# The last scatter columns of the edge sort in later stages, and another order of copies in the routed experts

## What was changed

The last 32 of the 1088 scatter columns leave the keys stage: 12 are issued in the context stage, which now comes ahead of the edges stage, and 20 in the edges stage. The wait for all scatters moves from GpSimd at the end of the keys stage to the sync engine ahead of the load of the sorted records. In the edges stage VectorE makes the picks ahead of its wait for that load. The records, places and later tables share one buffer. In the routed stage ScalarE and VectorE copy the hidden tile of turn j-1 ahead of the rows of turn j+1, and the routing factor is read one turn earlier.

```diff
 EARLY = 4
+LATE_C, LATE_E = 12, 20
 MID = float(N // 2)
...
+
+def scatter_columns(pool, A, T, S, lo, hi):
+
+    for c in range(lo, hi):
+        pool.indirect_dma_start(out=A["recs"][:, :], out_offset=bass.IndirectOffsetOnAxis(ap=T.place[:, c:c + 1], axis=0),
+                                in_=T.rec[:, c, :], in_offset=None).then_inc(S["scat"][c % 2], 16)
...
                     wait_apart(pool, S["pool_passed"], S["ring"], n + 1)
-                    for c in range(n * UNIT, (n + 1) * UNIT):
-
-                        pool.indirect_dma_start(out=A["recs"][:, :],
-                                                out_offset=bass.IndirectOffsetOnAxis(ap=T.place[:, c:c + 1], axis=0),
-                                                in_=T.rec[:, c, :], in_offset=None).then_inc(S["scat"][0], 16)
+                    scatter_columns(pool, A, T, S, n * UNIT, (n + 1) * UNIT)
...
             def _(sp):
+                for h in range(2):
+                    sp.wait_ge(S["scat"][h], 16 * ROWS // 2)
                 v = A["recs"].rearrange("(r c) w -> r c w", c=P)
...
                                         pattern=[[1, TILES]], channel_multiplier=-1).then_inc(S["consts"], 1)
+                scatter_columns(pool, A, T, S, ROWS - LATE_E, ROWS)
                 for i, (p, g) in enumerate(parts):
...
                 nc.vector.tensor_scalar(past[:, :], step_f[0:TILES, :], cum[:, 0:1], None, ALU.is_ge).then_inc(S["d_dv2"], 1)
-                dve.wait_ge(S["d_load"], 32)
-                for a in range(2):
-                    for p, g in parts:
-
-                        nc.vector.tensor_scalar(plane[p, a, g, :], raw[p, g, :, a], -MID, None, ALU.add).then_inc(S["d_plane"], 1)
                 dve.wait_ge(S["d_pe"], 2)
                 link(nc.vector.tensor_scalar(base[:, :], low[:, 0:ALL_STEPS], float(P), -MID, ALU.mult, ALU.add))
                 link(nc.vector.tensor_tensor(chunk[:, :], step_f[:, :], high[:, 0:ALL_STEPS], ALU.add))
                 link(nc.vector.tensor_scalar(chunk[:, :], chunk[:, :], 0.0, float(ROWS - 1), ALU.max, ALU.min))
                 link(nc.vector.tensor_scalar(tile_f[:, :], low[0:1, 0:ALL_STEPS], float(TILES - 1), None, ALU.min))
-                nc.vector.tensor_copy(T.tile_of[:, :], tile_f[:, :])
                 for g in range(GROUPS):
                     nc.vector.tensor_scalar(pick[:, g, :], chunk[:, :], float(g * P), pidx[:, 0:1], ALU.subtract,
                                             ALU.is_equal).then_inc(S["d_pick"], 1)
+                dve.wait_ge(S["d_load"], 32)
+                for a in range(2):
+                    for p, g in parts:
+
+                        nc.vector.tensor_scalar(plane[p, a, g, :], raw[p, g, :, a], -MID, None, ALU.add).then_inc(S["d_plane"], 1)
+                nc.vector.tensor_copy(T.tile_of[:, :], tile_f[:, :])
                 dstw = T.dst_w[:, :].rearrange("p (t x c) -> p t x c", x=2, c=STEPS)
...
                 power(1)
-                for c in range(EARLY * UNIT, ROWS):
-
-                    pool.indirect_dma_start(out=A["recs"][:, :],
-                                            out_offset=bass.IndirectOffsetOnAxis(ap=T.place[:, c:c + 1], axis=0),
-                                            in_=T.rec[:, c, :], in_offset=None).then_inc(S["scat"][c % 2], 16)
+                for c in range(EARLY * UNIT, ROWS - LATE_C - LATE_E):
+                    scatter_columns(pool, A, T, S, c, c + 1)
                     block_no, at = divmod(c - EARLY * UNIT - POWER_AT, PER_BLOCK)
                     if block_no >= 0 and at == 0:
                         power(block_no + 2)
-                for h in range(2):
-                    pool.wait_ge(S["scat"][h], 16 * (ROWS - EARLY * UNIT) // 2 + (16 * EARLY * UNIT if h == 0 else 0))
...
+            @block.gpsimd
+            def _(pool):
+                scatter_columns(pool, A, T, S, ROWS - LATE_C - LATE_E, ROWS - LATE_E)
+
...
         place = sb("place_f", [P, C])
-        node_i = sb("node_i", [P, C], I32)
+        node_i = T.src_t[:, 0:C]
         node = sb("node", [P, C])
-        slot_i = sb("slot_i", [P, SLOT_TILES], I32)
+        slot_i = T.src_t[:, C:C + SLOT_TILES]
         slot = sb("slot", [P, SLOT_TILES])
...
         ones_f = sb("ones_f", [1, P])
-        spot = sb("spot", [P, C], I32)
+        spot = T.src_t[:, C + SLOT_TILES:2 * C + SLOT_TILES]
         pads = sb("pads", [P, SLOT_TILES])
...
         part = sb("part_r", [P, 4])
-        pre = sb("pre", [P, 2, FF])
+        pre = T.src_t[:, 0:2 * FF].bitcast(F32).rearrange("p (u f) -> p u f", u=2)
         act_h = sb("act_h", [P, 2, FF])
...
-                    dve.wait_ge(S["s_up"], j + 1)
+                    dve.wait_ge(S["s_tr"], j + 1)
                     dve.wait_ge(S["s_ob"], j + 1)
...
                 rows_low(0, 0)
+                factor(0, 0, expert(0))
                 for j, it, u in four(dve):
                     if not (isinstance(j, int) and j < 2):
                         sums_out(j - 2, u + 2, expert(j - 2))
+                    if not (isinstance(j, int) and j == 0):
+                        h_low(j - 1, u + 3)
                     if not (isinstance(j, int) and j == LAST):
                         rows_low(j + 1, u + 1)
-                    if not (isinstance(j, int) and j == 0):
-                        h_low(j - 1, u + 3)
+                        factor(j + 1, u + 1, expert(j + 1))
                     e = expert(j)
                     bias(j, u, e)
-                    factor(j, u, e)
                 sums_out(LAST - 1, 2, expert(LAST - 1))
...
                 for j, it, u in four(act):
+                    if not (isinstance(j, int) and j == 0):
+                        h_high(j - 1, u + 3)
                     if not (isinstance(j, int) and j == LAST):
                         rows_high(j + 1, u + 1)
-                    if not (isinstance(j, int) and j == 0):
-                        h_high(j - 1, u + 3)
                     if not (isinstance(j, int) and j < 2):
...
         T.ksum = sb("ksum", [P, K])
-        with nc.sbuf_tensor("rec", [P, ROWS, 3], F32) as T.rec, nc.sbuf_tensor("place_i", [P, ROWS], I32) as T.place:
-            ranks_stage(nc, A, T, S)
-            keys_stage(nc, A, T, S)
+        hold = sb("hold", [P, 4 * ALL_STEPS])
+        T.rec = hold[:, 0:3 * ROWS].rearrange("p (c w) -> p c w", w=3)
+        T.place = hold[:, 3 * ROWS:4 * ROWS].bitcast(I32)
+        T.dst_w = hold[:, 0:2 * ALL_STEPS]
+        T.src_t = hold[:, 2 * ALL_STEPS:3 * ALL_STEPS].bitcast(I32)
+        T.tile_of = hold[0:1, 3 * ALL_STEPS:4 * ALL_STEPS].bitcast(I32)
+        ranks_stage(nc, A, T, S)
+        keys_stage(nc, A, T, S)
         nc.clear_and_free_semaphores(passing)
         nc.all_engine_barrier()
         for name in ("x_par x_bias p_far p_aux s_raw s_p x_out p_ring p_built p_inv p_hot p_mm s_par s_ob s_tr "
                      "s_rT s_up s_gelu s_pre s_down s_ht s_hT s_high s_low s_rTh s_hTh").split():
             S[name] = ctx.enter_context(nc.semaphore(name))
-        T.dst_w = sb("dst_w", [P, 2 * ALL_STEPS])
         T.w_1 = sb("w_1", [P, K, D])
         T.mix = sb("mix", [P, K, D])
         T.expert = sb("expert", [P, TILES, 2])
-        with nc.sbuf_tensor("src_t", [P, ALL_STEPS], I32) as T.src_t, nc.sbuf_tensor("tile_of", [1, ALL_STEPS], I32) as T.tile_of:
-            edges_stage(nc, A, T, S)
-            context_stage(nc, A, T, S)
-            with nc.sbuf_tensor("y", [P, TILES, D], F32) as T.y:
-                nodes_stage(nc, A, T, S)
-                shared_stage(nc, A, T, S)
+        context_stage(nc, A, T, S)
+        edges_stage(nc, A, T, S)
+        with nc.sbuf_tensor("y", [P, TILES, D], F32) as T.y:
+            nodes_stage(nc, A, T, S)
+            shared_stage(nc, A, T, S)
         T.expert_of = sb("expert_of", [1, SLOT_TILES], I32)
         T.changed = sb("changed", [1, SLOT_TILES], I32)
         T.ids = sb("ids", [P, SLOT_TILES, 2], I32)
```

## What the kernel has to compute

```python
xn = _layernorm(x)                                   # x: 8192 x 512, float32
x = x + gnn(xn, src, dst, edge_weight) + linear_attention(xn)
x = x + moe(_layernorm(x))
# gnn: h = xn @ weight.T ; out = segment_sum(vals[:, None] * h[col], row)   139264 edges, unsorted by row
# linear_attention: 8 heads; q softmax over the head's 64 columns, k softmax of elu(k)+1 over the nodes,
#   context = k^T v, out = (q context) @ w_proj + b_proj
# moe: 2 shared experts + top 2 of 8 routed experts, each D=512 -> F=256 -> D=512 with erf GELU
```

## Where the time went without the edit

| what | us |
|---|---|
| median of 3 runs (lowest, highest) | 4501.63 (4499.47, 4503.81) |
| the profiled execution | 4500.71 |
| its span | 4499.0 |
| TensorE busy | 3806.5 (85%) |
| VectorE busy | 2711.4 (60%) |
| GpSimd busy | 2615.3 (58%) |
| ScalarE busy | 642.2 (14%) |

### Profiler output for the unedited kernel

How to read it: one execution, slowest core, us unless ns; L and a number is a source line. 1 busy time by engine, 2 the same in 40 slices (tenths; PEclk the granted TensorE clock), 3 DMA queues, 4 the chain that set the end, 5 groups by cost and what they waited for, 6 DMA issues and landing times. The chain is left out here.

```text
span 4499.0 us, 58032 instructions
## 1 busy us (share of the span) xinstructions
PE 3806.5 (85%) x12105; PEld 1906.3 (42%) x12106; DVE 2711.4 (60%) x5579; ACT 642.2 (14%) x1116; POOL 2615.3 (58%) x2629
## 2 busy tenths in 40 slices
PE   5869999887888659888899889898799994888886
PEld 2114444444444333333333333333455552677775
DVE  7875544443444358787888878788444446755554
ACT  5002111111111110000000000000011111144443
POOL 0667777777777727777777777777000003166564
PEclk7559999899998879999999999999899997999999
DMA  0021111111111037777777777777211113177776
GB/s 17 5 67 39 48 58 29 39 48 29 57 29 54 24 88 229 221 227 226 227 225 223 229 224 226 224 223 226 75 61 56 61 59 124 39 131 123 124 125 99
DMA packets 262594, 521.55 MB, mean 116 GB/s; under 512 B 75047, under 2 KB 112679, under 8 KB 260110
## 3 DMA queue, kind: packets, MB, share of 16 engines
q0 software_dynamic: 157440, 375.68, 32.7%
q1 hardware_dynamic: 104974, 144.21, 9.4%
HBM read 414.60 MB, written 105.11 MB: 116 GB/s over the span
## 5 line engine op out<-in xcount | busy, mean ns | idle before, releaser
L872 POOL DMA_INDIRECT rows<-h_dram,idx x1152 | 1114.0, 967 | 377.1 <-issue 257.5
L959 PE MATMUL sums<-rows,onehot 128*128 128x512 f32 x2304 | 1124.7, 622 | 168.4 <-DMA rows<-h_dram,idx 99.3
L546 POOL DMA_INDIRECT recs_dram<-rec,place_i x960 | 936.8, 976 | 307.5 <-issue 307.4
L906 DVE TENSOR_TENSOR y<-y,sums 128x512 f32 x1152 | 792.0, 687 | 201.0 <-PE sums L959 84.9
L959 PEld LDWEIGHTS sums<-rows,onehot 128*128 128x128 f32 x2304 | 405.4, 193 | 871.6 <-DVE onehot L887 443.0
L887 DVE TENSOR_SCALAR onehot<-iota_f,dw 128x128 f32<-128x128 f32 x1157 | 414.7, 359 | 0.0
L1043 POOL TENSOR_TENSOR rstd<-mv,half 128x4 f32<-128x4 f32 x16 | 16.2, 1011 | 525.0 <-DVE mv L1064 525.0
L1468 POOL DMA_INDIRECT out<-w,ids x136 | 215.9, 1587 | 129.0 <-DMA out<-w,ids 86.2
L1050 ACT ACTIVATE pr<-logit 128x32 f32<-128x32 f32 x16 | 3.7, 229 | 1806.9 <-DVE logit L1094 1806.9
L1176 PE MATMUL up<-tT,w 128*128 128x512 f32 x512 | 253.0, 657 | 0.0
L1457 POOL DMA_INDIRECT dst_w<-yn_dram,ids x136 | 134.7, 990 | 198.4 <-DVE part_r L1503 87.4
(11 more groups left out here) (288 smaller groups left out, 4987.3 us busy)
## 6 DMA issues: line engine op xcount, KB each, us to landing
xin<-in_x SPq DMA_DIRECT2D x18, 1024.0 KB, 8.0
rows<-h_dram,idx POOLq DMA_INDIRECT x1152, 3.7
recs_dram<-rec,place_i POOLq DMA_INDIRECT x1088
qT_sb<-qT_dram SPq DMA_DIRECT2D x65, 256.0 KB, 4.0
xs<-in_x SPq DMA_DIRECT2D x65, 256.0 KB, 5.0
qT_dram<-qT SPq DMA_DIRECT2D x16, 1024.0 KB, 3.9
h_dram<-h_sb SPq DMA_DIRECT2D x16, 1024.0 KB, 5.4
yn_dram<-dst_w SPq DMA_DIRECT2D x64, 256.0 KB, 2.1
```

The lines of the kernel that those rows point to most:

```text
L546: pool.indirect_dma_start(out=A["recs"][:, :], out_offset=bass.IndirectOffsetOnAxis(ap=T.place[:, c:c + 1], axis=0), in_=T.rec[:, c, :], i ...
L872: pool.indirect_dma_start(out=rows[:, slot, :], out_offset=None, in_=A["h"][:, :], in_offset=bass.IndirectOffsetOnAxis(ap=idx[:, u, c:c + ...
L906: nc.vector.tensor_tensor(y[:, t, :], y[:, t, :], sums[:, s % ARING, :], ALU.add).then_inc(S["n_y"], 1)
L959: ins = nc.tensor.matmul(sums[:, s % ARING, :], onehot[:, s % ARING, :], rows[:, s % GRING, :], start=True, stop=True)
```

## Forecast, written ahead of the run

The prediction took GpSimd's scatters to set the keys stage's end alone, and TensorE to wait for the low half of hT in the routed stage. 4501.63 - 17 - 22 = 4462 us, range 4442 to 4482.

## Measured

The edit hardly moved the run time (-0.17%).

The kernel after takes 4494.15 us (median of 20 runs, 4487.65 to 4503.76), the kernel before 4501.98 us beside it; the ratio is 0.9983 with a 95% interval of 0.9977 to 0.999. That is 7.8 us, where 39 were forecast (17 and 22). The profiled execution took 4493.29 us, its span is 4491.1 us against 4499.0.

A forecast was written before the change was run, and what follows sets the result against it.

The forecast's parts named there:

- the stage part: Keys stage to nodes stage: scatters moved and stages reordered, nodes start near 1636 instead of 1653, a gain of 17 us.
- one more register load a turn and bias later, so I count 22: Routed stage, VectorE: the extra load each turn cuts the gain from up to 24 us to 22.
- The way to end slower: Routed stage: bias behind rows and factor delays GELU and transposes 0.3 us a turn, costing 41 us, 4526 us; slower 0.05.
- The gain of the copies: Routed stage: copying h ahead of the next rows ends TensorE's 0.175 us wait, up to 24 us over 136 turns.
- VectorE does set the end of the keys stage: End of keys stage: without the last 32 columns GpSimd finishes near 1537.7, so VectorE's 1542.3 sets the end.
- The 7.6 us between the last scatter and the next stage: Keys stage to context: drain and barriers take at most the same 7.6 us, so the context starts by 1549.9.
- The drain ahead of the load: Edges stage, ahead of the sorted records' load: an estimated 3 us, with the load starting near 1595.
- its 12 columns: Context stage: 12 scatter columns take 15.1 us, a little over the 13.6 us from context start to nodes.
- the matmuls of the tables: Edges stage: GpSimd's plane ended 12.0 us after the load's issue; with picks earlier, matmuls start near 1607 instead of 1610.70.
- the 20 columns in the edges stage: Edges stage: 20 scatter columns take 25.2 us while VectorE and TensorE build the step tables.
- the early factor frees rows which nothing waits for: Routed stage: reading the factor early frees gathered rows sooner, which nothing waits for; no gain counted.

## Review

### Why the prediction was wrong

**The main cause.** The forecast was a gain of 39 us, 17 from the moved scatters and the new order of stages (the stage part) and 22 from the routed stage (4501.63 less 39 is 4462.6, written as 4462); measured were 7.8. In the routed stage a turn is the work on one of 136 tiles of rows. The change makes VectorE read the expert's number into a register three times a turn instead of twice, and the third load stands between the short factor copy and the bias, where little hides it. With everything else of the change kept, sparing that load in three turns of four, and moving it ahead of the copy of the rows in the fourth, brought the kernel from 4494.15 to 4426.34 us. So the load in that place costs about 68 us, and it ate a gain that was larger than forecast, in the routed stage above all.

**The step that failed: "one more register load a turn and bias later, so I count 22".** The load was seen and priced at 2 us of 24 over 136 turns, 0.015 us each. It costs half a microsecond a turn (67.8 / 136). A hint was at hand: the chain of work that ended last in the kernel before has, between 4000 and 4100 us, pieces of 0.38 to 0.55 us in VectorE's queue at the line of the load. In the trace after, 0.83 us or more pass from the start of the factor to the start of the bias, of which the factor's own work is 0.15. The late bias makes GELU late and GELU the transposes of the hidden tile, for which TensorE waited 37.3 us in a stretch of 480 us with 109 turns; its weight loads for them, one step ahead of the matmuls, waited 56.7 us, 0.52 a turn. With the factor left behind the bias they waited 0.7 us in that stretch, and the two kernels differ by 70.2 us (4494.15 less 4423.98), 0.52 a turn too. The Trainium skill (DMA: Bandwidth & Descriptors, section "Latency and other measured facts") gives a tensor load a floor of about 600 ns. The trace differs for the tensor load here, which fetches the register's value: its own record takes 0.31 us in the median of 327 and 0.30 at least, and the rest of the 0.83 goes to register arithmetic (0.19) and the queue's other small instructions behind it.

**The way to end slower named the right chain, but the wrong link and too small a price.** The forecast named a late bias that delays GELU and the transposes as the strongest way to lose, at 41 us, and put it down to the bias standing behind the rows and the factor. The chain came about. But standing behind them costs next to nothing: with the load spared and that order kept, TensorE waits 4.3 us for GELU in the same stretch. It is the load between them that delays the bias. The kernel did not end slower because two gains outweighed the loss. The stage part alone gave 23.1 us; copying the hidden tile ahead of the next rows, with the factor left behind the bias, gave 55.7 more (4479.71 to 4423.98); taking the factor early, with its load, took 70.2 back (4423.98 to 4494.15). These steps add up to the measured gain because each starts where the one before ended; they are not a second measurement of it.

**The gain of the copies was right in its cause and sized at less than half.** The forecast took TensorE's wait for the low half of the hidden tile, 0.175 us a turn, as all there was to win: 24 us. With the new order and the factor left behind the bias it measured those 55.7 us, 0.41 us a turn. The idle time ahead of the matmul understated the wait, as the matmuls overlap: without the wait the second product starts 0.16 us before the record of the first product ends, with it 0.17 us after. So the start moved by some 0.33 of the 0.41 us a turn, and the gap showed half of that. The weight loads, one step ahead of the matmuls, showed 40.0 us of idle in 113 turns of the kernel before, 0.35 us a turn, and 0.0 once the wait was gone. Where the rest of the 0.41 us comes from stays open.

**The stage part was right in its order of events, with terms off to both sides.** Forecast 17 us, measured alone 23.1 (0.9934 to 0.9968 of 4502.84, so 14 to 30, which takes in the forecast); in the traces the nodes stage starts 22.5 us earlier with this part alone and 24.2 with the whole change. VectorE does set the end of the keys stage once GpSimd stops early. The 7.6 us between the last scatter and the next stage were carried over as an upper bound for the new seam; the context's first row came 1.2 us after VectorE's last update. How much of the 7.6 us was GpSimd's own end of the stage stays open; from its last scatter of the keys stage to its next it now takes 6.7 us, 4.9 of them before VectorE's last update ends. That update itself ended 4.1 us earlier than before (2.4 with the stage part alone), for which no run gives a reason. The drain ahead of the load, estimated at 3 us, took 1.2. Against that the context stage took 18.1 us (1539.43 to 1557.50) where 15.1 were counted for its 12 columns, with nothing for the seam behind them; the matmuls of the tables started 12.8 us after the load's issue where 12.0 were counted, and the 20 columns in the edges stage took 27.0 us where 25.2 were.

**That the early factor frees rows which nothing waits for** held as far as the time shows it: the kernel with the early factor and the spared load (4426.34) and the one with the factor behind the bias (4423.98) differ by 2.4 us, within their intervals.

### What to carry to other kernels

A register load on an engine's queue takes time of its own, and only what stands ahead of it can cover it: here, in the median turn, 0.83 us passed from the start of the factor to the start of the bias, with a load between, and 0.21 without it. Before moving a short operation in front of the critical one, see whether it brings a load with it; put the load behind a long copy, or keep the register from the turn before. To size what a wait of TensorE is worth, read the idle time of its weight loads beside that of the matmuls, as here they showed 0.35 us a turn where 0.41 was won and 0.52 where 0.52 was lost, the matmuls 0.17 and 0.34; and where a change has a part that gains and one that loses, time the parts alone, as the 0.2% here were a gain of 1.8% and a loss of 1.6%.

### What was not expected of the hardware

Where instructions of GpSimd and VectorE meet in the edges stage, some take longer. Beside VectorE's picks four scatters in a row took 1.13 to 1.16 us and one 1.40, where 0.96 is the rule; two more, beside other VectorE instructions, took 1.26 and 1.50. VectorE's cast of the tile numbers took 3.19 us beside GpSimd's two subtractions (from 1596.82 on, the subtractions from 1596.64 on), and 0.75 us in the kernel before, where it ran alone; the two subtractions took 3.72 us together instead of 3.22. One by one (ns: the shorter, their mean, the longer; before, then after):

```profile
L367 POOL TENSOR_TENSOR plane<-sorted,plane x2: 487/1626/2764, 1594.4 to 1597.2; 128x1024 fp32r<-128x1024 f32 x1, 64x128 fp32r<-64x128 f32 x1
L374 POOL TENSOR_TENSOR plane<-sorted,plane x2: 1000/1877/2754, 1596.6 to 1599.4; 128x1024 fp32r<-128x1024 f32 x1, 64x128 fp32r<-64x128 f32 x1
```

The first subtraction kept its length, the cast ended 0.6 us behind that one's end, and the second subtraction took 1.00 us instead of 0.49. The Trainium skill (SBUF — State Buffer, section "SBUF: two separate sides") describes a pair of ports that GpSimd shares with VectorE instructions of certain kinds (those in a two-port mode and, against a GpSimd instruction that reads SBUF, those with two inputs there): whichever starts first has it for its whole instruction, and the other one is held. The trace agrees for the cast and the two subtractions, in the order and lengths just told; that this port is the cause is not shown by any run. The scatters together took some 2 us longer and the subtractions half a microsecond.

The register loads, too, were not all alike. Between the bias and the sums 0.92 us passed in one turn of the trace after and 1.52 in the next, where the load's own record took 0.88 us; over the stretch from 3900 to 4380 us it took 0.31 in the median and 1.02 at most. No run here tells why some take so long.
